# A GroupNorm, attention and convolution kernel: x in 1 MB transfers, the first weights earlier, one aggregation of the statistics

## The chip, the cores and the metric

The kernel runs on the 8 cores of one Trainium2 chip. Each core takes one image of the batch, and the cores exchange nothing. The metric is the device time of the slowest core in microseconds (us). A core has five engines with queues of their own: TensorE (PE in the profile, its weight loads PEld), VectorE (DVE), ScalarE (ACT), GpSimd (POOL) and SyncE (SP), which issues most of the DMA transfers here.

## The reference

Two residual layers on x of shape (8, 128, 128, 128), float32. Cut to what matters:

```python
x = x + L0(_gn(x), w_qkv, w_out, b_out)   # linear attention: softmax of k over all pixels, 4 heads
x = x + L1(_gn(x), weight)                # 3x3 convolution, 128 -> 128 channels

def _gn(v, G=32, eps=1e-5):               # 32 groups of 4 channels
    g = v.reshape(B_, G, C_ // G, H_, W_)
    m = mean(g, axis=(2, 3, 4)); s = var(g, axis=(2, 3, 4))
    return ((g - m) / sqrt(s + eps)).reshape(v.shape)
```

The first normalisation needs the mean and the variance of each group over the whole image, so nothing of the attention's keys can start before all of x has been read.

## The kernel before

On a core, channels lie on the 128 partitions, and the 16384 pixels are 16 blocks of 1024 (b0 to b15, 512 KB each). A row of a block is 4 KB per channel in HBM, and a channel's rows of neighbouring blocks lie side by side. Only the first stage, here called the head, is touched by the change; it ends at the first key product, about 38 us into the span. After it come the 16 blocks of attention, a chain of small products, and the convolution, which fills the rest.

**The loads.** SP issues x as 15 transfers of 512 KB and two halves of 256 KB (L318, L322), then `gmat`, `b_sb` and `wk_raw` (L324, all three counted by one semaphore, `weights_loaded`), then the first three blocks of `x_turned` and the other weights. All are in one queue and are served in that order on each DMA engine.

**The statistics.** DVE makes a `bn_stats` record of each half block (L806). After b12 `fold_early_stats` aggregates the 26 records so far (L794) and writes the result back as one record; after b15 `bn_aggr` (L819) aggregates that and the last 6, and signals `moments_ready`. In between, after b0, b3, b6 and b7, DVE makes the low parts of blocks 0, 2, 4 and 6 (L816), for which it waits on `head_high` of ACT.

**The second moments of x.** For b0 to b12 PE turns the block (`head_turn`, 8 transposes, L362), ACT rounds it or copies it (L615, L621), DVE or POOL takes the low part, and PE multiplies the parts into `cov_ps` (`head_moments`, L374 for split blocks, L371 for the whole blocks 1, 3, 7 and 9). `MOMENTS_AFTER` says which blocks' moments follow which turn in PE's program: after b5 those of 2 and 3, after b7 those of 4 and 5, after b12 those of 9 and 10. A turn also waits until the bank it uses, three blocks back, is free.

**The end of the head.** PE waits for `late_stats`, runs a few products that only keep it busy (`keep_clock`, L380), waits for `weights_loaded` and `moments_ready`, and multiplies the means by `gmat` (L398). DVE makes `dev` and `var_in` (L822, L825), PE multiplies `var_in` (L401), DVE adds eps (L831), POOL takes the power (L1086), ACT scales the key weights (L674), and PE starts the keys (L412) behind the moments of block 11 and some more `keep_clock`. POOL works through points of tile 0 and the low parts of blocks 5, 8, 10, 11 and 12; its `first_power` stands between those of 11 and 12.

Of the kernel before, what the change touches and what calls it, by code (L numbers as in the profile page):

```python
# [28 lines left out]
SUB = HALF // 128  # L29
GRAM = 1 + CH  # L30
TURNED = 3

# [19 lines left out]
DVE_LOWS_AFTER = (0, 3, 6, 7)  # L52
MOMENTS_AFTER = {1: (0,), 2: (1,), 5: (2, 3), 7: (4, 5), 9: (6,), 10: (7,), 11: (8,), 12: (9, 10)}
HEAD_PLACE = 1


STATS_EARLY = 13

# [36 lines left out]
WARM_FIRST, WARM_TURN, WARM_LINK, WARM_CHAIN = 12, 3, 3, 4  # L95
WARM_STATS, WARM_MEAN, WARM_KEYS = (2, 1), 2, 3

# [14 lines left out]
def build(nc, x, x_turned, w_key, w_value, w_query, w_out, b_out, w_top, w_middle, w_bottom, identity, group_mean, head_mask, out):  # L112
# [3 lines left out]
    with ctx:  # L116
        def sb(name, shape, dt=f32):
            return ctx.enter_context(nc.sbuf_tensor(name, shape, dt))

        def sem(name):  # L120
            return ctx.enter_context(nc.semaphore(name))
# [4 lines left out]
        def placed(name, shape, offset, dt=f32):  # L126
# [57 lines left out]
        x_stats = sb("x_stats", [CH, 2 * BLOCKS * 6])  # L184
        early_stats = sb("early_stats", [CH, 6])
        moments = sb("moments", [CH, 2])
# [26 lines left out]
        names = '''ident_loaded weights_loaded conv_weights_loaded chain_weights_loaded zeros_set constants_set  # L213
            head_turned head_high head_copied head_low_dve head_low_pool head_summed lows_taken early_done late_stats tail_high tail_low cov_done weights_step weights_made stats_done moments_ready mean_done mean_taken dev_ready var_in_ready var_done
            var_eps_ready rstd_ready wk_negated wk_ready key_done max_ready exp_ready alpha_ready et_done et_ready gram_done gram_added
# [4 lines left out]
        (ident_loaded, weights_loaded, conv_weights_loaded, chain_weights_loaded, zeros_set, constants_set,  # L220
         head_turned, head_high, head_copied, head_low_dve, head_low_pool, head_summed, lows_taken, early_done, late_stats, tail_high, tail_low, cov_done, weights_step, weights_made, stats_done, moments_ready, mean_done, mean_taken, dev_ready, var_in_ready, var_done,
         var_eps_ready, rstd_ready, wk_negated, wk_ready, key_done, max_ready, exp_ready, alpha_ready, et_done, et_ready, gram_done, gram_added,
# [3 lines left out]
         far_summed, near_summed, lower_spread, spread, origin_added, edge_added) = (sem(n) for n in names)  # L226
        x_loaded = [sem(f"x_loaded{n}") for n in range(BLOCKS + 1)]
        turned_loaded = [sem(f"turned_loaded{n}") for n in range(TURNED)]
# [30 lines left out]
        def block_of(b):  # L259
            return x_flat[:, (1 + b * BLOCK_ROWS) * WIDTH:(1 + (b + 1) * BLOCK_ROWS) * WIDTH]  # L260

        def rows_of(t):
# [53 lines left out]
        def _(sp):  # L316
            for b in range(BLOCKS - 1):
                sp.dma_start(block_of(b), x[:, b * BLOCK:(b + 1) * BLOCK]).then_inc(x_loaded[b], 16)  # L318

            for h in range(2):  # L320
                half = slice(h * HALF, (h + 1) * HALF)
                sp.dma_start(block_of(BLOCKS - 1)[:, half], x[:, (BLOCKS - 1) * BLOCK:][:, half]).then_inc(x_loaded[BLOCKS - 1 + h], 16)  # L322
            for dst, src in ((gmat, group_mean), (b_sb, b_out), (wk_raw, w_key)):
                sp.dma_start(dst[:, :], src).then_inc(weights_loaded, 16)  # L324

# [29 lines left out]
        def _(pe):  # L355
# [8 lines left out]

            def head_moments(b):

                pe.wait_ge(*head_ready(b))
                for i in range(2 * SUB):
                    if b in WHOLE_BLOCKS:
                        pixels = head_copy_of(b)[:, i, :]  # L370
                        last = pe.matmul(cov_ps[:, 0:CH], pixels, pixels, start=(b == 0 and i == 0), stop=False)  # L371
                    else:
                        parts = head_parts[:, SPLIT.index(b) % HEAD_SLOTS, i, :]
                        last = pe.matmul(cov_ps, parts[:, 0:CH], parts, start=(b == 0 and i == 0), stop=False)  # L374
                last.then_inc(head_summed, 1)

            def keep_clock(times, source, place):

                for _ in range(times):
                    pe.matmul(place, source, source, start=True, stop=True)  # L380
# [17 lines left out]
            pe.matmul(stat_ps[:, 0:1], gmat[:, :], moments[:, 0:1], start=True, stop=True).then_inc(mean_done, 1)  # L398
            keep_clock(WARM_MEAN, ident[:, :], warm_ps)
            pe.wait_ge(var_in_ready, 1)  # L400
            pe.matmul(stat_ps[:, 1:2], gmat[:, :], var_in[:, :], start=True, stop=True).then_inc(var_done, 1)  # L401
            head_moments(HEAD_BLOCKS - 2)
            keep_clock(WARM_KEYS, ident[:, :], warm_ps)

# [380 lines left out]
        def _(dve):  # L785
# [4 lines left out]

            def fold_early_stats():
                count = STATS_EARLY * BLOCK // 2
                dve.wait_ge(stats_done, 1)
                then(early_done, 1, dve.bn_aggr(early_stats[:, 1:3], x_stats[:, 0:6 * 2 * STATS_EARLY]))  # L794
                record = x_stats[:, 6 * (2 * STATS_EARLY - 1):6 * 2 * STATS_EARLY]
                for half in range(2):
                    dve.memset(record[:, 3 * half:3 * half + 1], float(count))
                    dve.tensor_copy(record[:, 3 * half + 1:3 * half + 2], early_stats[:, 1:2])
                    last = dve.tensor_scalar(record[:, 3 * half + 2:3 * half + 3], early_stats[:, 2:3], float(count), None, ALU.mult)
                last.then_inc(stats_done, 1)  # L800

            for b in range(BLOCKS):
                for h in range(2):
                    j = 2 * b + h
                    dve.wait_ge(x_loaded[b + h if b == BLOCKS - 1 else b], 16)
                    last = dve.bn_stats(x_stats[:, 6 * j:6 * j + 6], block_of(b)[:, h * HALF:(h + 1) * HALF])  # L806
                    if 0 <= 2 * BLOCKS - 2 - j < len(WARM_STATS):
                        last.then_inc(late_stats, 1)
                if b == STATS_EARLY - 1:
                    last.then_inc(stats_done, 1)  # L810
                    fold_early_stats()
                if b in DVE_LOWS_AFTER:
                    turned = DVE_LOWS[DVE_LOWS_AFTER.index(b)]

                    dve.wait_ge(head_high, SPLIT.index(turned) + 1)
                    dve.tensor_tensor(head_part(turned, 1), head_bank(turned), head_part(turned, 0).bitcast(f32), ALU.subtract).then_inc(head_low_dve, 1)  # L816
            last.then_inc(stats_done, 1)
            dve.wait_ge(stats_done, 3)
            then(moments_ready, 1, dve.bn_aggr(moments[:, :], x_stats[:, 6 * (2 * STATS_EARLY - 1):]))  # L819
            dve.wait_ge(mean_done, 1)  # L820
# [382 lines left out]
```

## Time and profile before

| what | value |
|---|---|
| time, median of 3 runs | 233.44 us (233.31 to 233.88) |
| the profiled execution's own time | 233.98 us |
| its span (slowest core, core 6) | 232.1 us |
| spans of the eight cores | 229.6 to 232.1 us |
| PE busy | 225.4 us, 97% of the span |
| DVE, ACT, POOL busy | 82%, 51%, 38% |
| DMA moved | 26.51 MB, HBM read 17.89 MB |

The span runs from the first to the last instruction of the slowest core; 1.9 us of the time lie outside it. A high busy share of PE does not say that PE sets the time in the head: there its queue holds products that only keep it busy.

### The profile page before, as it was taken

How to read it: one execution, taken by the hardware profiler on the slowest of the kernel's cores; microseconds unless marked ns; L12 is line 12 of the kernel's file. 1: busy time of each engine (PE TensorE's matmuls, PEld its weight loads, DVE VectorE, ACT ScalarE, POOL GpSimd, SP SyncE). 2: the span in 40 equal slices, each digit the busy share in tenths (PEclk: the TensorE clock that was granted, in tenths of full speed). 3: DMA queues.
4: the chain of work that ended last, by engine and by line, in shares of the span. 5: the costliest groups of instructions: out<-in, count | busy, mean ns of one | idle time of the engine just before them, and what ended most of it. 6: DMA issues, size and time to landing. Idle time of an engine off the chain costs nothing.

```text
span 232.1 us, 3570 instructions; the slowest of 8 cores (229.6 to 232.1 us)
## 1 busy us (share of the span) xinstructions
PE 225.4 (97%) x1336; PEld 187.8 (81%) x1336; DVE 189.9 (82%) x271; ACT 118.9 (51%) x201; POOL 89.0 (38%) x55
## 2 busy tenths in 40 slices
PE   8899998999999999999999999999999999999993
PEld 8799996587688688689988877878778787787993
DVE  0699981899999899889458888899999999996554
ACT  2377781656676357769056444837372535231221
POOL 1179995100000000000439980799999930000000
PEclk9999999999999999999999999999999999999999
DMA  5999996022342342340000000404004040422422
GB/s 145 263 325 330 313 319 205 7 91 95 122 154 91 129 144 94 110 163 3 1 0 3 0 0 20 165 0 179 3 0 184 0 181 0 181 95 90 181 92 91
DMA packets 8321, 26.51 MB, mean 114 GB/s; under 512 B 1008, under 2 KB 3056, under 8 KB 7408
## 3 DMA queue, kind: packets, MB, share of 16 engines
q1 hardware_dynamic: 7888, 26.09, 32.9%
q10 hardware_dynamic: 416, 0.20, 0.3%
q8 instruction: 11, 0.18, 0.3%
q14 instruction: 6, 0.05, 0.1%
HBM read 17.89 MB, written 8.39 MB: 113 GB/s over the span
## 4 chain that ended last, share of the span: by engine, by line
PE 54%; issue 25%; SPq 8%; DMA 6%; DVE 2%; POOL 1%; ACT 1%; DVEq 0%; POOLq 0%; ACTq 0%
PE psum L559 15%; PE psum L565 15%; PE psum L560 15%; DMA wk_raw<-in_w_key 6%; SPq L318 4%; PE psum L412 3%; SPq L324 3%; PE psum L439 2%; PE psum L424 1%; DVE space L840 1%; POOL pool_sums L1103 1%; SPq L322 1%; PE psum L520 1%; PE psum L534 1%; PE psum L523 1%
## 5 line engine op out<-in xcount | busy, mean ns | idle before, releaser
L559 PE MATMUL psum<-win_hi,wc_hi 128*128 128x512 f32 (+1 forms) x162 | 60.3, 378 | 0.0
L560 PE MATMUL psum<-win_lo,wc_hi 128*128 128x512 f32 (+1 forms) x162 | 59.3, 372 | 0.0
L565 PE MATMUL psum<-win_hi,wc_lo 128*128 128x512 f32 (+1 forms) x162 | 42.8, 372 | 0.0
L901 DVE TENSOR_TENSOR win_lo<-points,win_hi 128x1024 fp32r<-128x1024 f32 x24 | 38.2, 1596 | 1.9 <-ACT win_hi L650 1.3
L560 PEld LDWEIGHTS psum<-win_lo,wc_hi 128*128 128x128 f32 x162 | 30.7, 189 | 6.1
L559 PEld LDWEIGHTS psum<-win_hi,wc_hi 128*128 128x128 f32 x162 | 30.5, 188 | 6.1 <-issue 0.2
L1103 POOL TENSOR_TENSOR pool_sums<-x_all 128x1024 f32<-128x1024 f32 x4 | 10.4, 2606 | 63.6 <-issue 53.6
L565 PEld LDWEIGHTS psum<-win_hi,wc_lo 128*128 128x128 f32 x162 | 28.9, 189 | 6.0
L650 ACT ACTIVATE win_hi<-points 128x1024 fp32r<-128x1024 f32 x24 | 25.3, 1059 | 16.4 <-PE psum L565 16.4
L439 PE MATMUL psum<-space 128*128 128x129 f32 x256 | 31.3, 274 | 0.0
L439 PEld LDWEIGHTS psum<-space 128*128 128x128 f32 x256 | 29.8, 191 | 0.2 <-issue 0.2
L412 PE MATMUL psum<-x_all,wk_now 128*128 128x512 f32 x64 | 29.9, 593 | 0.0
L637 ACT ACTIVATE space<-psum 128x512 f32<-128x512 f32 x32 | 17.3, 595 | 21.1 <-PE psum L424 21.1
L840 DVE TENSOR_SCALAR_CACHE_REDUCE space<-psum,neg_max 128x1024 f32<-128x1024 f32 x16 | 20.5, 1284 | 8.6 <-PE psum L412 8.5
L806 DVE BATCH_NORM_STATS2 x_stats<-x_all 128x6 f32<-128x512 f32 x32 | 19.7, 679 | 7.2 <-DMA x_all<-in_x 7.1
L424 PEld LDWEIGHTS psum<-ident,space 128*128 128x128 f32 x128 | 14.7, 141 | 8.2 <-issue 6.9
L627 ACT ACTIVATE space<-psum,neg_max 128x1024 f32<-128x1024 f32 x16 | 17.9, 1116 | 4.5 <-DVE space L840 4.5
L412 PEld LDWEIGHTS psum<-x_all,wk_now 128*128 128x128 f32 x64 | 11.0, 190 | 8.1 <-issue 8.1
L424 PE MATMUL psum<-ident,space 128*128 128x128 f32 x128 | 16.8, 274 | 0.2 <-ACT space L637 0.2
L1038 DVE TENSOR_TENSOR stage<-stage,far_sum 128x1024 f32<-128x1024 f32 (+1 forms) x9 | 15.4, 1712 | 0.0
L1125 POOL TENSOR_TENSOR points<-points,x_all 128x1024 f32<-128x1024 f32 x4 | 10.6, 2640 | 10.4 <-ACT points L597 9.0
L1037 DVE SCALAR_TENSOR_TENSOR stage<-far_sum,stage 128x1024 f32<-128x1024 f32 (+1 forms) x9 | 14.3, 1591 | 0.1
(158 smaller groups left out, 348.3 us busy)
## 6 DMA issues: line engine op xcount, KB each, us to landing
space<-in_x_turned SPq DMA_DIRECT2D x16, 516.0 KB, 3.2
x_all<-in_x SPq DMA_DIRECT2D x15, 512.0 KB, 14.9
out<-stage SPq DMA_DIRECT2D x7, 1024.0 KB, 3.9
x_all<-in_x SPq DMA_DIRECT2D x2, 256.0 KB, 19.6
out<-stage SPq DMA_DIRECT2D x1, 512.0 KB, 4.4
out<-stage SPq DMA_DIRECT2D x1, 256.0 KB, 2.2
base<-in_w_top SPq DMA_DIRECT2D x1, 192.0 KB, 11.6
dve_sums<-in_w_middle SPq DMA_DIRECT2D x1, 192.0 KB, 11.1
```

The source lines that it names most:

```text
L412: last = pe.matmul(place, wk_now[:, :], block_of(b)[:, half], start=True, stop=True)
L424: last = pe.transpose(et_banks[h][:, i * 128:(i + 1) * 128], e_block[:, b % 2, at:at + 128], ident[:, :])
L439: last = pe.matmul(gram_ps, et[:, b % 2, n, :], xt[:, b % TURNED, n, :], start=(n == 0), stop=(n == 2 * SUB - 1))
L559: pe.matmul(place, wc_hi[:, i, w], hi, start=(c == 0), stop=False)
L560: pe.matmul(place, wc_hi[:, i, w], lo, start=False, stop=False)
L565: last = pe.matmul(place, wc_lo[:, i, w], win_hi[t % 2][:, i, quads, dx:dx + WIDTH], start=False, stop=(c == KSIZE - 1))
L627: act.activation(e_block[:, b % 2, :], key_ps[b % 2], ACT.Exp, bias=neg_max[:, b + 1:b + 2], scale=-1.0).then_inc(exp_ready, 1)
L637: act.activation(et[:, b % 2, SUB * h:SUB * (h + 1), :], et_banks[h].rearrange("n (s c) -> n s c", c=CH), ACT.Identity).then_inc(et_ready, 1)
L650: act.activation(inner(pair_of(win_hi[t % 2], pair)), pair_of(points_of(t), pair), ACT.Identity).then_inc(win_hi_ready, 1)
L806: last = dve.bn_stats(x_stats[:, 6 * j:6 * j + 6], block_of(b)[:, h * HALF:(h + 1) * HALF])
L840: dve.tensor_scalar(e_block[:, b % 2, :], key_ps[b % 2], 1.0, neg_max[:, b:b + 1], ALU.mult, ALU.min, accum_out=neg_max[:, b + 1:b + 2]).t ...
L901: dve.tensor_tensor(lo, pair_of(points_of(t), pair), hi.bitcast(f32), ALU.subtract).then_inc(win_lo_ready, 1)
```

## The change

Four edits. SP loads b3 to b12 in five transfers of 1 MB, two blocks each, with one semaphore for both blocks. The three first weights are issued ahead of b13 instead of after b15. `fold_early_stats` goes, and one `bn_aggr` reads all 32 records. On PE the moments of block 10 leave their place after the turn of b12: half of them stand between the product of the means and the product of the variances, in place of two `keep_clock` products, and half after the latter; `keep_clock` before the means falls from 2 and 1 to 0 and 1, and the one before the keys from 3 to 1.

```diff
+LOADS = ((0, 1), (1, 2), (2, 3), (3, 5), (5, 7), (7, 9), (9, 11), (11, 13), (13, 14), (14, 15))
+FIRST_WEIGHTS_AFTER = 13
-MOMENTS_AFTER = {1: (0,), 2: (1,), 5: (2, 3), 7: (4, 5), 9: (6,), 10: (7,), 11: (8,), 12: (9, 10)}
+MOMENTS_AFTER = {1: (0,), 2: (1,), 5: (2, 3), 7: (4, 5), 9: (6,), 10: (7,), 11: (8,), 12: (9,)}
-STATS_EARLY = 13
-WARM_STATS, WARM_MEAN, WARM_KEYS = (2, 1), 2, 3
+WARM_STATS, WARM_KEYS = (0, 1), 1
...
-        x_loaded = [sem(f"x_loaded{n}") for n in range(BLOCKS + 1)]
+        x_loaded = [signal for begin, end in LOADS for signal in (end - begin) * [sem(f"x_loaded{begin}")]]
+        x_loaded += [sem(f"x_loaded_half{n}") for n in range(2)]
...
-            for b in range(BLOCKS - 1):
-                sp.dma_start(block_of(b), x[:, b * BLOCK:(b + 1) * BLOCK]).then_inc(x_loaded[b], 16)
+            for begin, end in LOADS:
+                sp.dma_start(blocks_of(begin, end), x[:, begin * BLOCK:end * BLOCK]).then_inc(x_loaded[begin], 16)
+                if end == FIRST_WEIGHTS_AFTER:
+                    for dst, src in ((gmat, group_mean), (b_sb, b_out), (wk_raw, w_key)):
+                        sp.dma_start(dst[:, :], src).then_inc(weights_loaded, 16)
...
-            for dst, src in ((gmat, group_mean), (b_sb, b_out), (wk_raw, w_key)):
-                sp.dma_start(dst[:, :], src).then_inc(weights_loaded, 16)
...
-            def head_moments(b):
+            def head_moments(b, begin=0, end=2 * SUB):
...
-                for i in range(2 * SUB):
+                for i in range(begin, end):
...
-                last.then_inc(head_summed, 1)
+                if end == 2 * SUB:
+                    last.then_inc(head_summed, 1)
...
-            keep_clock(WARM_MEAN, ident[:, :], warm_ps)
+            head_moments(HEAD_BLOCKS - 3, 0, SUB)
             pe.wait_ge(var_in_ready, 1)
             pe.matmul(stat_ps[:, 1:2], gmat[:, :], var_in[:, :], start=True, stop=True).then_inc(var_done, 1)
+            head_moments(HEAD_BLOCKS - 3, SUB, 2 * SUB)
             head_moments(HEAD_BLOCKS - 2)
...
-                if b == STATS_EARLY - 1:
-                    last.then_inc(stats_done, 1)
-                    fold_early_stats()
...
-            dve.wait_ge(stats_done, 3)
-            then(moments_ready, 1, dve.bn_aggr(moments[:, :], x_stats[:, 6 * (2 * STATS_EARLY - 1):]))
+            dve.wait_ge(stats_done, 1)
+            then(moments_ready, 1, dve.bn_aggr(moments[:, :], x_stats[:, :]))
```

## Rows read from the trace of the kernel before

**Rows 1.** Chain that ended last, core 6: start us, us, what.

```profile
20.52 15.04 DMA wk_raw<-in_w_key
35.60 0.40 PE psum L398 x2
36.62 0.38 PE psum L401 x2
38.73 1.73 PE psum L412 x4
```

**Rows 2.** DVE in order of time, core 6: start, us, instructions, idle before.

```profile
21.51 1.21 DVE L816 TENSOR_TENSOR head_parts<-psum,head_parts 128x1024 fp32r<-128x1024 f32 x1
22.64 6.20 DVE L806 BATCH_NORM_STATS2 x_stats<-x_all 128x6 f32<-128x512 f32 x10
28.87 0.86 DVE L794 BATCH_NORM_AGGREGATE early_stats<-x_stats 128x2 f32<-128x156 f32 x1
30.04 3.65 DVE L806 BATCH_NORM_STATS2 x_stats<-x_all 128x6 f32<-128x512 f32 x6
33.72 0.34 DVE L819 BATCH_NORM_AGGREGATE moments<-x_stats 128x2 f32<-128x42 f32 x1
36.10 0.16 DVE L822 TENSOR_TENSOR dev<-moments,psum 128x1 f32<-128x1 f32 x1 [2.04 <-PE psum L398]
37.04 0.16 DVE L831 TENSOR_SCALAR var_eps<-psum 128x1 f32<-128x1 f32 x1 [0.29 <-PE psum L401]
```

**Rows 3.** The same view of DVE on core 0.

```profile
34.88 0.15 DVE L822 TENSOR_TENSOR dev<-moments,psum 128x1 f32<-128x1 f32 x1 [0.72 <-PE psum L398]
```

**Rows 4.** Spans of cores, mean granted clock.

```profile
core 0: 230.8 us, clock 1.000
core 6: 232.1 us, clock 1.000
```

**Rows 5.** PE in order of time, core 6.

```profile
13.90 2.78 PE L362 MATMUL psum<-ident,x_all 128*128 128x128 f32 x24
16.44 1.19 PE L374 MATMUL psum<-head_parts 128*128 128x256 f32 x8
17.47 1.95 PE L371 MATMUL psum<-head_copy 128*128 128x128 f32 x16
19.26 2.17 PE L362 MATMUL psum<-ident,x_all 128*128 128x128 f32 x16
31.23 1.95 PE L371 MATMUL psum<-head_copy 128*128 128x128 f32 x16
32.94 1.20 PE L374 MATMUL psum<-head_parts 128*128 128x256 f32 x8
33.98 0.83 PE L380 MATMUL psum<-ident 128*128 128x128 f32 x6
```

**Rows 6.** SP's issues of b6 and of b15's second half, core 6: start, us.

```profile
4.79 0.57 SPq L318 DMA_DIRECT2D x_all<-in_x  x1
13.41 0.51 SPq L322 DMA_DIRECT2D x_all<-in_x  x1
```

**Rows 7.** Their transfers: count, KB, us from issue to landing.

```profile
x_all<-in_x SPq DMA_DIRECT2D x1, 512.0 KB, 12.7
x_all<-in_x SPq DMA_DIRECT2D x1, 256.0 KB, 19.2
```

**Rows 8.** Stretches of core 6: last columns clock, DMA share, GB/s.

```profile
9.00:29.00 20.00, 19.47 (x172) 19.00 (x171) 19.19 (x29) 13.78 (x16) 16.86 (x10) 1.00 1.00 321
32.00:34.00 2.00, 2.00 (x20) 2.00 (x19) 1.97 (x4) 1.80 (x3) 2.00 (x2) 1.00 0.98 337
```

**Rows 9.** The same stretches of core 7.

```profile
9.00:29.00 20.00, 20.00 (x179) 20.00 (x180) 19.33 (x35) 14.44 (x18) 18.20 (x11) 1.00 0.99 322
32.00:34.00 2.00, 1.80 (x16) 1.64 (x15) 1.29 (x5) 0.94 (x2) 1.51 (x1) 1.00 1.00 362
```

**Rows 10.** DMA queue of core 6, 9 to 29 us: packets, MB, share of 16 engines.

```profile
DMA packets 1799, 6.43 MB, mean 321 GB/s; under 512 B 197, under 2 KB 197, under 8 KB 1798
q1 hardware_dynamic: 1798, 6.41, 100.2%
```

**Rows 11.** The same queue, 144 to 150 us: one store of 1 MB.

```profile
q1 hardware_dynamic: 144, 1.05, 42.8%
```

**Rows 12.** ACT's DMA queue over the whole span, core 6.

```profile
q10 hardware_dynamic: 416, 0.20, 0.3%
```

**Rows 13.** POOL in order of time, core 6.

```profile
30.17 4.72 POOL L1082 TENSOR_TENSOR head_parts<-head_copy,head_parts 128x1024 fp32r<-128x1024 f32 x2
```

More of the change, by code:

```diff
@@ L184, in build @@
         x_stats = sb("x_stats", [CH, 2 * BLOCKS * 6])
-        early_stats = sb("early_stats", [CH, 6])
         moments = sb("moments", [CH, 2])
@@ L213, in build @@
         names = '''ident_loaded weights_loaded conv_weights_loaded chain_weights_loaded zeros_set constants_set
-            head_turned head_high head_copied head_low_dve head_low_pool head_summed lows_taken early_done late_stats tail_high tail_low cov_done weights_step weights_made stats_done moments_ready mean_done mean_taken dev_ready var_in_ready var_done
+            head_turned head_high head_copied head_low_dve head_low_pool head_summed lows_taken late_stats tail_high tail_low cov_done weights_step weights_made stats_done moments_ready mean_done mean_taken dev_ready var_in_ready var_done
             var_eps_ready rstd_ready wk_negated wk_ready key_done max_ready exp_ready alpha_ready et_done et_ready gram_done gram_added
@@ L220, in build @@
         (ident_loaded, weights_loaded, conv_weights_loaded, chain_weights_loaded, zeros_set, constants_set,
-         head_turned, head_high, head_copied, head_low_dve, head_low_pool, head_summed, lows_taken, early_done, late_stats, tail_high, tail_low, cov_done, weights_step, weights_made, stats_done, moments_ready, mean_done, mean_taken, dev_ready, var_in_ready, var_done,
+         head_turned, head_high, head_copied, head_low_dve, head_low_pool, head_summed, lows_taken, late_stats, tail_high, tail_low, cov_done, weights_step, weights_made, stats_done, moments_ready, mean_done, mean_taken, dev_ready, var_in_ready, var_done,
          var_eps_ready, rstd_ready, wk_negated, wk_ready, key_done, max_ready, exp_ready, alpha_ready, et_done, et_ready, gram_done, gram_added,
@@ L260, in block_of, with blocks_of @@
             return x_flat[:, (1 + b * BLOCK_ROWS) * WIDTH:(1 + (b + 1) * BLOCK_ROWS) * WIDTH]
+        def blocks_of(begin, end):
+            return x_flat[:, (1 + begin * BLOCK_ROWS) * WIDTH:(1 + end * BLOCK_ROWS) * WIDTH]
         def rows_of(t):
@@ L788, in then @@
                 dve.wait_ge(signal, value)
[L791 to L799, printed above, removed]
-                last.then_inc(stats_done, 1)
             for b in range(BLOCKS):
@@ L808, in _ @@
                         last.then_inc(late_stats, 1)
-                if b == STATS_EARLY - 1:
-                    last.then_inc(stats_done, 1)
-                    fold_early_stats()
                 if b in DVE_LOWS_AFTER:
```

## The prediction, as it was put on record

> **What bounds the kernel now.** I read first the chain of work that ended last, on core 6, the slowest core. The reader is to see that it runs through the head on a transfer: `wk_raw` is issued at 20.52 and lands at 35.56, and the product of the means starts at 35.60 [rows 1]. Call that start M. Then I read DVE beside it: its last aggregation ends at 33.72 + 0.34 = 34.06 and DVE then idles 2.04 us until PE has multiplied [rows 2]. So here 1.5 us pass between the finished moments and M, and the last step that ends is the landing of the weights.
>
> Second, the other cores. On core 0 `dev` starts at 34.88 and the span is 230.8, 195.9 us later; on core 6 it starts at 36.10 and the span is 232.1, 196.0 later [rows 2 to 4]. All behind `dev` is rigid, so the head's delay goes into the time one to one, and the core whose M is latest sets it. Core 0 waits only 0.72 us for PE, most of it the product itself: there the weights cost next to nothing, and M lies near 34.88 - 0.50 = 34.4 (0.50 is 36.10 - 35.60 on core 6).
>
> Third, PE in order of time. On core 6 it turns and multiplies with hardly a gap from 13.90 to 33.98 and runs `keep_clock` up to 34.8 [rows 5]. So without the weights M could not lie before 34.8 on core 6: PE and DVE (34.1) are close behind the transfer, and behind DVE are the loads, whose last half lands at 13.41 + 19.2 = 32.6 [rows 6, 7], 0.4 us before DVE takes it up at 30.04 + 3.65 x 5/6 = 33.1 [rows 2]. Four things lie within 1.5 us of each other; a gain in one meets the next.
>
> **The change part by part.** All times are core 6's.
>
> *Weights ahead of b13.* They land with b12 or soon after, far ahead of M, and the wait of 35.60 - 34.8 = 0.8 us beyond PE's own end goes. What it costs is that b13 to b15 come later by the time that 256 rows of 512 bytes and 128 of 4 bytes take, 24 per DMA engine. Below, by bytes alone: 128.5 KB at 321 GB/s is 0.4 us. Above, what the same three took behind x: 35.56 - 32.6 = 2.9 us. The nearest row is ACT's queue, mostly such small rows: 416 packets in 0.3% of 16 x 232 us, 27 ns each [rows 12]; 24 of them are 0.6 us, which I take.
>
> *1 MB transfers: what they win.* A row becomes 8 KB. Blocks 3 to 12 move 5.24 MB, 16.3 us at 321 GB/s. Below: nothing, since the DMA engines are full all that time (share 1.00) [rows 8] and the bytes stay; no row shows a long row to be slower, so I exclude a loss. Above, by the stores, whose rows are 8 KB: 128 packets in 42.8% of 16 x 6 us, 321 ns each [rows 11], against 1601 packets of 4 KB in 100.2% of 16 x 20 us, 200 ns each [rows 10]; two short rows cost 79 ns more than one long one, 40 times per engine: 3.2 us. Between them: cores 6 and 7 together read 643 GB/s while both load x in rows 64 KB apart, and 337 + 362 = 699 at 32 to 34 us, when what they load lies mostly side by side in HBM [rows 8, 9]. A longer run of neighbouring bytes is the nearest thing to that: 16.3 x (1 - 643/699) = 1.3 us. I take 1.3 and spread it evenly over the ten blocks.
>
> *1 MB transfers: what they cost.* Block 5 can be turned only when 6 has landed too. b6 landed at 4.79 + 12.7 = 17.5 [rows 6, 7]; four tenths of 1.3 earlier is 17.0. PE began the turn of b5 at 13.90 + 2 x 0.85 = 15.6 (three turns in 16.44 - 13.90) [rows 5], so it now stands for 1.4 us. Behind it on PE are the moments of 2 and 3 and the turns of 6 and 7: b6's turn starts at 19.26 + 1.4 = 20.7 and ends at 21.5, ACT rounds it until 22.6, and DVE, which waits for that, starts the low part of block 6 at 22.65 instead of 21.51. DVE has waited earlier as well, for b4 ahead of b3, but that wait is swallowed by this one.
>
> The Trainium skill (DMA: Bandwidth & Descriptors, Why a DMA increments its semaphore by 16 and not by 1) has a rule that speaks against this edit: only the full count of 16 says that a transfer's data are there, as each engine adds its own share. By that rule b5 waits for all of 5 and 6. If instead b5 could be used as soon as its own rows were in, DVE would end 1.15 us earlier and the sum below would be about 232.1.
>
> *One aggregation.* The fold goes: 30.04 - 28.87 = 1.17 us. The last aggregation grows from 42 to 192 values: 156 took 0.86 and 42 took 0.34 [rows 2], so 4.6 ns a value and 1.02 us, 0.68 more, all of it on the path.
>
> *The sum on DVE.* From 22.64 to 33.69 DVE did 18 records and the fold, so the records alone take 9.88. After: 22.65 + 1.13 (22.64 - 21.51) + 9.88 = 33.66, aggregation at 33.69, done at 34.7, M = 34.75. The last half of b15 lands at 32.6 + 0.6 - 1.3 = 31.9 and is wanted at 33.66 - 0.6 = 33.06, so it has 1.1 us of cover; beyond that every us is paid.
>
> *The sum on PE.* The moments of 9 ended at 32.94 [rows 5]; 1.4 later is 34.34, less a little that the turn of b7 used to wait. The moments of 10 (33.98 - 32.94 = 1.04) are out of the way and one `keep_clock` product (0.83 / 3, at most 0.28) remains: 34.6. PE is ready just before DVE.
>
> *Block 10's halves.* Between the two products lie 36.62 - 35.60 = 1.02 us [rows 1]; the first product's 0.25 and half the moments, 0.52, fit. If PE had no such gap the half would cost 0.52. From the second product to the keys PE took 38.73 - 36.62 = 2.11; now 0.38 + 0.52 + 1.06 + 0.22 = 2.18, 0.07 more. POOL's power is covered likewise: the low part of 11 ended at 34.89 [rows 13] and moves by about 0.8 with the copy of b5, to 35.7, while `var_eps` comes 1.6 us after M (37.20 - 35.60) [rows 1, 2], at 36.35; if that cover of 0.6 went, POOL would hold the keys. SP's issues are fewer, and the later ones wait for room in the queue as before.
>
> *Total.* 233.98 - 35.60 + 34.75 + 0.07 = 233.2. That is 0.8 below the profiled execution, but only 0.24 (0.1%) below the median, 233.44. The median's M, by the same rigid tail, lies near 35.60 - 0.54 = 35.06. I do not take the 0.54 off the forecast too: core 6's excess is the wait that the change removes, and cores 0 and 6 start alike without it.
>
> **The rivals.** About 0.3% (0.7 us) is what a measurement of this kernel can tell from no change: 232.74 to 234.14.
>
> *Faster: long rows load much faster.* If they go as the stores do (3.2 us), b6 is there at 16.2, PE stands for 0.6 instead of 1.4, and M falls by 0.8 to about 34.0: 232.5. It counts as faster from M below 34.3, so from b6 landing before about 16.5. For it: the stores [rows 11]. Against it: the DMA engines of both cores of a pair are full and together read no more than 699 GB/s [rows 8, 9], which a longer row does not raise. The Trainium skill (DMA: Bandwidth & Descriptors, Rules for kernel authors) stands beside this one: at least 1 MiB per DMA for the most bandwidth. Here a queue that never runs dry already gives 321 GB/s with 512 KB each.
>
> *Slower: the weights hold up the end of x.* One mechanism: small rows ahead of b13 and no faster loads. The last half then lands at 32.6 + 2.9 = 35.5, and 0.06 + 0.69 (a record) + 1.05 later M is 37.3: 235.8; with half of it, 1.5, M is 35.9: 234.4. It decides from where that half lands after 33.1, and makes the kernel slower than the median's bound once M passes 35.7, a landing after 33.9. For it: the 2.9 us [rows 1, 7]; the sum of the bytes ahead of the last record grows. Against it: the same slow engine delayed the weights before, so part of it is only moved.
>
> *The change does not do what it says.* If in the median run no core waits for weights, as core 0 does not [rows 3], the removed wait is worth nothing there; then PE's and DVE's ends alone count, and those move from about 34.8 to 34.75. That too ends within 0.3% and is in the forecast's case.
>
> **How the numbers follow.** The forecast (M from 34.3 to 35.6, 232.75 to 234.1) has 0.43, since two unsure terms of either sign lie on it. Faster 0.34: the store's rows and a shorter list of work on PE (1.04 + 0.55 less) and DVE (0.5 less) speak for it. Slower 0.23. The range goes from 232.2, somewhat below the store's price, to 234.7, the weights at about 1.8 us with no faster loads; about 2 in 10 is left out.
>
> **What would show it.** In the profile after: no wait of PE or ACT for `wk_raw`; a wait of PE for x of about 1.4 us before the turn of b5, near 17.0; no L794; one aggregation of about 1.02 us that ends at 34.7 on a late core; `dev` 0.6 us behind it; the tail still 196.0 us long. A DVE that waits for b13 to b15 would show the slower rival, a rate well above 321 GB/s from 12 to 27 us the faster one. The prediction is wrong if the long rows move the loads by more than 2 us or not at all.

## The result and the profile after

The changed kernel takes 235.81 us (median of 4 runs, 235.16 to 236.56), the kernel before beside it 233.58 us: a ratio of 1.0081, 95% interval 1.0041 to 1.012. It is slower by 2.2 us, and the forecast of 233.2 and its range (to 234.7) are both missed. The profiled run took 236.33 us. Its span is 233.4 us and 2.9 us lie outside it; the other three runs have 1.8 us outside, as the kernel before has 1.9. The section on why the prediction was wrong comes back to that extra us. Four executions in a slow state (237.86, 263.59, 264.68 and 264.70 us, the last three with one die at a granted clock of 0.82 to 0.86) are left out of all counts and medians.

The spans of the cores, with their mean granted clock, stand against [rows 4]:

```profile
core 0: 231.3 us, clock 0.999
core 2: 233.2 us, clock 0.994
core 4: 233.4 us, clock 0.989
core 6: 231.7 us, clock 0.996
```

First the head. DVE in order of time on core 4, the slowest core, answers to [rows 2]:

```profile
31.61 2.47 DVE L802 BATCH_NORM_STATS2 x_stats<-x_all 128x6 f32<-128x512 f32 x4 [0.76 <-DMA x_all<-in_x]
34.12 1.02 DVE L812 BATCH_NORM_AGGREGATE moments<-x_stats 128x2 f32<-128x192 f32 x1
35.76 0.15 DVE L815 TENSOR_TENSOR dev<-moments,psum 128x1 f32<-128x1 f32 x1 [0.61 <-PE psum L404]
```

The early aggregation is gone, the last one takes the 1.02 us that were forecast, nothing waits for `wk_raw`, and `dev` comes 0.6 us behind the aggregation. DVE waited 0.76 us for b14. `dev` starts at 35.76 here and at 35.78 on core 6, where it was 36.10 before. So the head of the slowest cores is not later than before, and yet the kernel is slower: the loss lies behind `dev`.

The time from `dev` to the end of the span was 195.9 to 196.4 us on all cores before. Now it is 195.9, 197.1, 198.1, 196.0, 197.6, 197.7, 195.9 and 197.5 on cores 0 to 7. The extra has two places.

**The clock.** PE in order of time on core 4 (start, us, instructions, idle before):

```profile
33.88 0.39 PE L386 MATMUL psum<-ident 128*128 128x128 f32 x2
35.29 0.35 PE L404 MATMUL psum<-moments,gmat 128*128 128x1 f32 x2 [1.02 <-DVE moments L812]
36.52 2.35 PE L379 MATMUL psum<-head_parts 128*128 128x256 f32 x12
38.67 0.63 PE L386 MATMUL psum<-ident 128*128 128x128 f32 x2
39.09 4.37 PE L419 MATMUL psum<-x_all,wk_now 128*128 128x512 f32 x8
```

The same lines on core 0:

```profile
36.15 1.68 PE L379 MATMUL psum<-head_parts 128*128 128x256 f32 x12
37.67 0.38 PE L386 MATMUL psum<-ident 128*128 128x128 f32 x2
37.89 3.60 PE L419 MATMUL psum<-x_all,wk_now 128*128 128x512 f32 x8
```

On core 4 the same twelve products take 2.35 us instead of 1.68, and the eight key products 4.37 instead of 3.60. The granted clock of core 4 by stretches (after the busy times: clock, DMA share, GB/s) says why:

```profile
34.00:36.00 2.00, 0.98 (x9) 0.81 (x7) 1.35 (x5) 1.22 (x2) 1.41 (x1) 1.00 0.89 278
36.00:38.00 2.00, 1.95 (x13) 1.74 (x13) 0.56 (x4) 0.40 (x1) 1.06 (x2) 0.80 0.99 321
38.00:40.00 2.00, 2.00 (x9) 1.48 (x8) 0.00 (x0) 0.00 (x0) 2.00 (x2) 0.50 0.25 79
40.00:42.00 2.00, 2.00 (x5) 0.85 (x4) 0.22 (x1) 0.00 (x0) 1.05 (x1) 0.84 0.00 1
```

TensorE fell from the full level (2.4 GHz) to the lower one (1.2 GHz) for between 3 and 4 us, soon after it had stood for 1.02 us ahead of the means' product. From `dev` to the key products of the fourth block core 4 takes 14.3 us and core 0 12.7.

**The last store.** On cores 1, 2, 5 and 7 all work up to the last matmul is on time, and then the last store, SP's 128 KB, takes 3.4, 4.3, 3.9 and 3.8 us to land instead of 2.2 to 2.5 on all cores of before. Core 2's DMA from 228 to 236 us: the rate in slices of 0.2 us, the queue of instruction loads, the last store.

```profile
GB/s 0 0 261 394 317 292 307 279 272 269 149 0 5 10 10 20 20 23 20 23 20 10 0 0 0 0 0 0 0 0 0 0 0 0 0 0 0 0 0 0
q8 instruction: 1, 0.02, 1.5%
out<-stage SPq DMA_DIRECT2D x1, 128.0 KB, 4.3
```

Core 0's, in the same stretch:

```profile
GB/s 0 0 0 159 333 323 343 313 292 277 287 264 33 0 0 0 0 0 0 0 0 0 0 0 0 0 82 0 0 0 0 0 0 0 0 0 0 0 0 0
q8 instruction: 1, 0.02, 1.0%
out<-stage SPq DMA_DIRECT2D x1, 128.0 KB, 2.2
```

And core 2's in the kernel before, from 227 to 233 us, where the stretch has no load of instructions:

```profile
DMA packets 816, 0.52 MB, mean 87 GB/s; under 512 B 48, under 2 KB 816, under 8 KB 816
out<-stage SPq DMA_DIRECT2D x1, 128.0 KB, 2.4
```

One packet of 16 KB of instructions falls in each stretch of after. On core 0 it comes alone, at 233.2, behind the stores. On core 2 it comes at 228.6, when the stores have just begun, and takes 1.9 us (1.5% of 16 engines in 8 us). Most of the stores' rows land meanwhile at the usual rate, and then a rest trickles in at 5 to 23 GB/s for 2 us more. The stretch of core 2 from 230.5 us, when the load has ended, to 232.4 us shows what that rest is:

```profile
DMA packets 50, 0.03 MB, mean 17 GB/s; under 512 B 3, under 2 KB 50, under 8 KB 50
q1 hardware_dynamic: 33, 0.02, 4.9%
q10 hardware_dynamic: 17, 0.01, 1.5%
```

These 50 are a sixteenth of the stores' 816 packets, and together they are busy for 6.4% of 16 engines, which is one engine without a pause. So the load went first on one of the 16 DMA engines, and that engine's share of the stores came behind it, packet by packet. (The trace does not name a packet's engine; this is read from the count and the share.) In the kernel before this load came at 222.6 to 225.2 on all cores.

### The profile page after: what moved, and what is told of

It reads as the page before. It is cut to its first block, busy times and chain, and to the rows that moved or that the text cites. A ratio compares the mean times of both kernels' runs of the same rounds, so it can differ in the third digit from the quotient of the medians.

```text
span 233.4 us, 3534 instructions; the slowest of 8 cores (230.0 to 233.4 us)
## 1 busy us (share of the span) xinstructions
PE 225.4 (97%) x1324; PEld 187.4 (80%) x1324; DVE 189.2 (81%) x264; ACT 118.9 (51%) x201; POOL 89.0 (38%) x55
## 4 chain that ended last, share of the span: by engine, by line
PE 57%; issue 25%; DMA 10%; SPq 3%; DVE 2%; POOL 1%; DVEq 0%; ACT 0%; POOLq 0%; ACTq 0%
PE psum L566 15%; PE psum L572 15%; PE psum L567 15%; DMA x_all<-in_x 10%; PE psum L419 5%; SPq L322 3%; PE psum L446 2%; PE psum L431 2%; PE psum L379 1%; DVE x_stats L802 1%; POOL pool_sums L1096 1%; PE psum L527 1%; SPq L325 1%; PE psum L541 1%; PE psum L530 1%
## 5 line engine op out<-in xcount | busy, mean ns | idle before, releaser
L446 PE MATMUL psum<-space 128*128 128x129 f32 x256 | 31.3, 274 | 0.0
L419 PE MATMUL psum<-x_all,wk_now 128*128 128x512 f32 x64 | 30.7, 605 | 0.0
L431 PE MATMUL psum<-ident,space 128*128 128x128 f32 x128 | 16.8, 274 | 0.1
L622 ACT ACTIVATE head_parts<-psum 128x1024 fp32r<-128x1024 f32 x9 | 9.2, 1027 | 10.5 <-PE psum L367 10.5
```

Of the source, the lines that this page charges most:

```text
L419: last = pe.matmul(place, wk_now[:, :], block_of(b)[:, half], start=True, stop=True)
L431: last = pe.transpose(et_banks[h][:, i * 128:(i + 1) * 128], e_block[:, b % 2, at:at + 128], ident[:, :])
L446: last = pe.matmul(gram_ps, et[:, b % 2, n, :], xt[:, b % TURNED, n, :], start=(n == 0), stop=(n == 2 * SUB - 1))
```

## The experiments

Twelve kernels, each compared with the kernel before on the same chip.

**1. The cut products put back.** `keep_clock`'s products in their old number, ahead of the means and the keys.

```diff
-WARM_STATS, WARM_KEYS = (0, 1), 1
+WARM_STATS, WARM_KEYS = (3, 2), 3
```

> The changed kernel with the six clock products that it cut put back: three ahead of and behind the last statistics each (3 and 2, in place of 0 and 1) and three ahead of the keys (in place of 1), so TensorE again has 1336 matmul records. Theory: two things made the changed kernel late behind dev, the clock (0.80 and 0.50 granted in 36 to 40 us on core 4, after TensorE had been idle 1.02 us ahead of the means' product), and one load of 16 KB of instructions that falls on the last store of cores 1, 2, 5 and 7, because TensorE's program is 24 records shorter. Both would be gone: granted clock 1.00 in 36 to 42 us on every core, last store of 2.1 to 2.5 us everywhere, span minus dev 195.9 to 196.1 on every core (195.9 to 198.1 in the changed kernel), time 233.2 to 233.8. Rival, the new order of the transfers is what costs: the tails stay up to 198 and the time at 235 to 236.

234.06 us, ratio 1.001 (0.9976 to 1.0043). All last stores take 2.2 or 2.3 us and the load of instructions is back at 223.8 to 227.5. The transfers are those of the changed kernel, so they are not what makes it slower. The clock was not cured everywhere: `late_stats` signals the 30th and 31st records, not the last, so on core 2 all products were through before the last record, and TensorE stood longer than before. Core 2, PE and then its clock:

```profile
36.11 0.35 PE L404 MATMUL psum<-moments,gmat 128*128 128x1 f32 x2 [1.68 <-DVE moments L812]
36.33 0.81 PE L379 MATMUL psum<-head_parts 128*128 128x256 f32 x4
```

```profile
36.00:38.00 2.00, 1.89 (x10) 1.66 (x11) 0.81 (x6) 0.00 (x0) 0.04 (x1) 0.70 0.96 315
```

Its tail is 197.7 us; on the other cores it is 196.4, 0.4 more than expected, since the three products ahead of the keys stand in PE's way (from `dev` to the first key 2.94 us instead of 2.50). This is also the only one of the ten executions whose slowest core has a mean clock under 0.996.

**2. The number alone.** Six products more behind block 0's turn, none at the means.

```diff
-WARM_FIRST, WARM_TURN, WARM_LINK, WARM_CHAIN = 12, 3, 3, 4
+WARM_FIRST, WARM_TURN, WARM_LINK, WARM_CHAIN = 12, 9, 3, 4
```

> The changed kernel with six clock products more at a place that has no part in the means: nine behind block 0's turn in place of three, where TensorE then waits 0.8 us for VectorE anyway. The count of TensorE's instructions is that of the kernel before, the gap ahead of the means' product stays. If the place of the instruction load is a matter of the count, the last store takes 2.1 to 2.5 us on all cores and the load comes near 223 us again; if the clock is a matter of the gap, some late core still shows a granted clock under 1.00 in 36 to 42 us and a tail of 197 to 198. Time 233.3 to 235.3, by whether the slowest core is among them. If the late store has another cause, four cores or so keep a last store of 3.4 to 4.3 us and the time stays at 235 to 236.

235.49 us, ratio 1.0041 (1.0003 to 1.008); the profiled execution took 233.39. In it the load of instructions is back at 223.1 to 224.6 on all eight cores, and all last stores take 2.2 or 2.3 us:

```profile
q8 instruction: 1, 0.02, 1.4%
out<-stage SPq DMA_DIRECT2D x1, 512.0 KB, 4.6
```

(core 2, 222 to 226 us: the load now falls beside an earlier store, which nobody waits for at the end). Only TensorE's program was edited, so the place of this load follows the length of that program, and with it goes the late store. All tails of the profile are 195.9 to 196.0 with a clock of 1.00 from 34 to 42 us. The slower executions have no trace, but the mean granted clock of each core is on record for every execution. In the seven that took 234.63 us or more the slowest core has 0.989 to 0.993; in the other three it has 0.996 or more. In the traces of programs of this length a core whose clock fell once within its work has 0.993, and the others of such a trace have 0.996 or more. So the count cured the late store, and the gap still let the clock fall in seven of ten executions; where in them it fell, no trace shows.

**3. The cut alone, on the kernel before.**

```diff
-WARM_STATS, WARM_MEAN, WARM_KEYS = (2, 1), 2, 3
+WARM_STATS, WARM_MEAN, WARM_KEYS = (0, 1), 0, 1
```

> The kernel before with the changed kernel's cut of clock products alone (0 and 1 at the last statistics, none behind the means' product, 1 ahead of the keys: six fewer). Loads, weights, aggregations and block 10 stay. Theory: the loss comes with this part. The instruction load falls on the last store of about half of the cores (3.4 to 4.3 us, tails 197 to 198) and, where TensorE is idle ahead of the means' product, the granted clock falls under 1.00 in 36 to 42 us. Time 235 to 236. Rival, the cut of products costs nothing: tails 195.9 to 196.0 on all cores and a time of 233.0 to 233.6, 0 to 0.3 under the kernel before.

236.52 us, ratio 1.01 (1.0067 to 1.0133): this part alone is as slow as the whole change. Last stores of 3.8 to 4.0 us on cores 0, 2, 3 and 6, and a clock under 1.00 on cores 0, 3, 4 and 6. Core 0, PE and its clock:

```profile
34.51 0.38 PE L398 MATMUL psum<-moments,gmat 128*128 128x1 f32 x2 [1.45 <-DMA wk_raw<-in_w_key]
35.77 2.00 PE L374 MATMUL psum<-head_parts 128*128 128x256 f32 x8
```

```profile
36.00:38.00 2.00, 2.00 (x11) 2.00 (x11) 0.10 (x1) 0.40 (x1) 1.82 (x2) 0.50 0.74 225
38.00:40.00 2.00, 2.00 (x5) 0.94 (x5) 0.00 (x0) 0.00 (x0) 2.00 (x2) 0.69 0.20 64
```

Tails reach 199.2 us, where a core has both.

**4. The transfers alone, on the kernel before.** 1 MB for b3 to b12 and the weights ahead of b13, as in the change's diff.

> The kernel before with the changed kernel's transfers alone: x in 1 MB for blocks 3 to 12, first weights behind block 12. Two aggregations, all clock products and block 10 whole stay. By the prediction's terms the wait for wk_raw (landing at 34.3 to 35.6) goes, and the means' product follows VectorE, which ends near 34.2 to 34.9 on late cores with the small aggregation of 0.34 us: the largest dev stays near 35.0 or 35.5, tails 195.9 to 196.1 on all cores, time 232.9 to 233.6. Rival, the loads bring the late last store: tails of 197 to 198 on some cores and 235 to 236.

233.99 us, ratio 0.9985 (0.9952 to 1.0018). All tails are 195.9 us. The largest `dev` is 36.15, not 35.0 to 35.5: on the late cores DVE's moments are ready at 35.1, but PE, which works there without a gap from 30 us on, is through with its products only at 35.7. The wait for `wk_raw` is gone and PE has taken its place.

**5. The gap filled.** Three products behind the 31st record and four behind the last, eight in all as before.

```diff
-WARM_STATS, WARM_KEYS = (0, 1), 1
+WARM_STATS, WARM_KEYS = (3, 4), 1
...
-                pe.wait_ge(late_stats, n + 1)
+                pe.wait_ge(*((late_stats, 1), (stats_done, 1))[n])
...
-                    if 0 <= 2 * BLOCKS - 2 - j < len(WARM_STATS):
+                    if j == 2 * BLOCKS - 2:
```

> The changed kernel with the gap ahead of the means' product filled: three clock products behind the 31st statistics and four behind the 32nd (the last), one ahead of the keys; eight in all, the number of the kernel before. In the changed kernel core 4's TensorE is idle for 1.02 us there and its granted clock then falls to 0.50; with the products put back at other places it was idle 1.68 us on core 2 and fell too. Theory: with the gap filled the granted clock stays 1.00 in 36 to 42 us on every core, the last store takes 2.1 to 2.5 us, span minus dev is 195.9 to 196.1 everywhere, and the times lie close together at 233.4 to 233.9 instead of 233.4 to 236.1. Rival, the clock falls for another reason than the gap: times still reach up to 236, with a core under 1.00 in the profile.

234.01 us, ratio 1.0002 (0.9981 to 1.0024), and its twelve executions lie between 233.86 and 234.56. All tails are 195.9 to 196.0, the clock is 1.00, the last stores take 2.2 or 2.3 us, and in none of the twelve executions has any core a mean clock under 0.997. So the changed kernel with the eight products back is as fast as the kernel before. What is left is the products' own price. Core 5, PE and DVE:

```profile
34.15 1.73 PE L386 MATMUL psum<-ident 128*128 128x128 f32 x14
35.71 0.28 PE L404 MATMUL psum<-moments,gmat 128*128 128x1 f32 x2
```

```profile
33.53 1.02 DVE L812 BATCH_NORM_AGGREGATE moments<-x_stats 128x2 f32<-128x192 f32 x1
36.10 0.15 DVE L815 TENSOR_TENSOR dev<-moments,psum 128x1 f32<-128x1 f32 x1 [1.55 <-PE psum L404]
```

The moments are ready at 34.55 and the seven products hold the means' product back to 35.71.

**6. The fold put back into it.** The early aggregation and its fold as in the kernel before, one product behind the last record (`WARM_STATS` 3 and 1), `WARM_TURN` 6 for the count.

> The kernel of the filled gap with the early aggregation and its fold put back (so that the last aggregation takes 0.34 us and not 1.02; three clock products behind the 31st statistics, one behind the last). If VectorE has slack for the fold of 1.17 us in its waits for blocks 14 and 15 (0.29 to 1.11 us in the changed kernel), dev comes 0.2 to 0.7 us earlier on late cores and the time is 232.9 to 233.5; if VectorE has no slack on the slowest core, the last statistics come 1.2 us later, dev 0.5 us later, and the time is 233.9 to 234.4. Clock and last store as with the filled gap.

233.88 us, ratio 0.9998 (0.9971 to 1.0024): no difference to one aggregation. Core 0, DVE:

```profile
30.06 0.86 DVE L805 BATCH_NORM_AGGREGATE early_stats<-x_stats 128x2 f32<-128x156 f32 x1
34.17 1.33 DVE L817 BATCH_NORM_STATS2 x_stats<-x_all 128x6 f32<-128x512 f32 x2 [0.48 <-DMA x_all<-in_x]
35.53 0.34 DVE L830 BATCH_NORM_AGGREGATE moments<-x_stats 128x2 f32<-128x42 f32 x1
```

The fold holds DVE from 30.06 to 31.22; the aggregation is 0.68 shorter. The two prices cancel within what can be measured. One of its eleven executions (235.57 us) has a slowest core with a mean clock of 0.991.

**7. Fewer products at the start, on the kernel before.** The count of the changed kernel, with the means' products left alone.

```diff
-WARM_FIRST, WARM_TURN, WARM_LINK, WARM_CHAIN = 12, 3, 3, 4
+WARM_FIRST, WARM_TURN, WARM_LINK, WARM_CHAIN = 9, 0, 3, 4
```

> The kernel before with six clock products fewer at its very beginning (9 in place of 12 ahead of block 0, none in place of 3 behind it), so that TensorE's program has the count of the changed kernel and the gap ahead of the means' product is filled as before. If the load of instructions falls by count, the last store of some cores takes 3.4 to 4.3 us, their tails are 197.0 to 198.0 with a granted clock of 1.00 in 34 to 42 us, and the time is 234.5 to 235.8. If the late store goes with the gap or the clock, all tails are 195.9 to 196.1 and the time 233.3 to 234.0. A clock that falls in the first 15 us would show as a later dev, apart from both.

236.79 us, ratio 1.0112 (1.0074 to 1.015). The late store is there on cores 0, 3 and 7 (4.2, 3.7 and 4.1 us). Core 0's clock was full around the means, and its tail is still 197.8 us:

```profile
36.00:38.00 2.00, 1.92 (x17) 1.73 (x16) 0.72 (x6) 0.48 (x2) 0.77 (x1) 1.00 0.89 313
38.00:40.00 2.00, 2.00 (x16) 1.76 (x16) 0.16 (x1) 0.40 (x1) 1.75 (x2) 1.00 0.48 164
```

```profile
q8 instruction: 1, 0.02, 0.6%
out<-stage SPq DMA_DIRECT2D x1, 128.0 KB, 4.2
```

The early cut cost something else too: cores 0 and 7 fell to the lower clock within the first 10 us, and `dev` came at 37.1 and 37.5 there, at 36.1 or earlier on the other six. Core 0 from 9 to 12 us:

```profile
9.00:12.00 3.00, 3.00 (x15) 3.00 (x15) 3.00 (x5) 1.02 (x1) 0.69 (x1) 0.50 0.96 302
```

On core 4 of the same run PE stood for 1.42 us ahead of the means and the clock stayed at 1.00:

```profile
35.62 0.38 PE L398 MATMUL psum<-moments,gmat 128*128 128x1 f32 x2 [1.42 <-DMA wk_raw<-in_w_key]
```

An idle TensorE there is a risk of the lower clock, not a certainty.

**8. x in 512 KB, otherwise the filled gap.** `LOADS` one block each.

> The kernel of the filled gap with x in 512 KB transfers for blocks 0 to 14 and the first weights still ahead of block 13. By the prediction's term the 1 MB transfers win 1.3 us (0 to 3.2) for the end of x, so without them blocks 13 to 15 would land 1.3 us later, dev would be about 36.5 on late cores and the time 234.8. Rival, the 1 MB transfers win nothing: block 15 lands at 32 to 33.5 as with them, blocks 4 to 12 land one by one, and the time is 233.3 to 233.8.

234.78 us, ratio 1.004 (1.0026 to 1.0055), 0.8 above the filled gap. On the mean of the eight cores the last half of b15 lands at 33.1 us, and at 31.9 with 1 MB: 1.3 us, the size that was forecast. On the latest core, which sets the time, it is 34.7 against 32.6, 2.1 us. Both are from one profile each. From 31 us on core 6's DVE waits for x twice:

```profile
31.46 1.92 DVE L802 BATCH_NORM_STATS2 x_stats<-x_all 128x6 f32<-128x512 f32 x3 [1.20 <-DMA x_all<-in_x]
34.68 0.69 DVE L802 BATCH_NORM_STATS2 x_stats<-x_all 128x6 f32<-128x512 f32 x1 [1.29 <-DMA x_all<-in_x]
```

So the 1 MB transfers do win what the prediction hoped for, and the filled gap hid part of it behind its products.

**9 and 10. The gap filled with less.** Kernel 9 puts the first half of block 10's moments ahead of the means' product and one `keep_clock` product before that; kernel 10 keeps the change's order with two products behind the last record. Products behind block 0's turn (`WARM_TURN` 9 and 8) hold the count in both. The diffs are against kernel 5, the filled gap.

Kernel 9:

```diff
-WARM_STATS, WARM_KEYS = (3, 4), 1
+WARM_STATS, WARM_KEYS = (1, 0), 1
...
+            head_moments(HEAD_BLOCKS - 3, 0, SUB)
             pe.wait_ge(weights_loaded, 16 * 3)
             pe.wait_ge(moments_ready, 1)
...
-            head_moments(HEAD_BLOCKS - 3, 0, SUB)
+            head_moments(HEAD_BLOCKS - 3, SUB, 2 * SUB)
             pe.wait_ge(var_in_ready, 1)
...
-            head_moments(HEAD_BLOCKS - 3, SUB, 2 * SUB)
```

Kernel 10:

```diff
-WARM_STATS, WARM_KEYS = (3, 4), 1
+WARM_STATS, WARM_KEYS = (0, 2), 1
```

> The kernel of the filled gap, filled with work that has to be done anyway: the first half of block 10's moments stands ahead of the means' product, the second half between it and the variance product, with one clock product behind the 31st statistics, none behind the last and one ahead of the keys; six products more behind block 0's turn hold the count. In the kernel of the filled gap core 5's moments were ready at 34.55 us and the seven products held the means' product back to 35.71. Here TensorE is through at some 34.95 (34.15, a product of 0.22 and a half of 0.6). If that was the limit, the largest dev falls from 36.1 to 35.3 to 35.7, and the time from 234.0 to 233.2 to 233.6, with a granted clock of 1.00 throughout. Rival, a gap of some 0.5 us that stays on late cores is enough for the clock to fall in some executions: times spread up to 235 and more.

> The kernel of the filled gap with two clock products behind the last statistics in place of three and four (five more behind block 0's turn hold the count). They fill some 0.4 of the 1.0 us gap. If the overrun was the limit, the largest dev is 35.3 to 35.8 and the time 233.2 to 233.7; if the gap that is left lets the clock fall, times reach 235 and some core shows a granted clock under 1.00 in 36 to 42 us.

233.89 us, ratio 0.9987 (0.9959 to 1.0015), and 233.76 us, ratio 0.999 (0.9956 to 1.0024): the lowest times, 233.06 and 233.04, are 0.8 below the lowest of the filled gap, but the medians are not. What was feared for kernel 10 came true in part: in four of its twelve executions, of 234.0 to 235.9 us, the slowest core has a mean clock of 0.992 or 0.993, and in two of kernel 9's. In kernel 10's profile (233.34 us) the largest `dev` is 35.52 and the clock 1.00. Kernel 9's (235.2 us) has a largest `dev` of 37.49 on core 1, and the reason is at another place than the rival said. PE, then the clock:

```profile
17.67 0.55 PE L367 MATMUL psum<-ident,x_all 128*128 128x128 f32 x3 [2.09 <-DMA x_all<-in_x]
```

```profile
18.00:21.00 3.00, 3.00 (x18) 3.00 (x17) 3.00 (x5) 1.94 (x2) 1.12 (x2) 0.58 1.01 336
```

This is the wait for the second pair of blocks. Here it was 2.09 us long, the lower clock followed, and the head ended late.

**11. The weights last.** Kernel 10 with `gmat`, `b_sb` and `wk_raw` behind b15 again.

> The kernel of two products with the first weights behind the halves of block 15, as the kernel before has them. By the prediction's terms the weights ahead of block 13 cost the end of x 0.6 us (0.4 to 2.9), and behind it wk_raw lands last. So here blocks 13 to 15 land 0.4 to 0.8 us earlier, wk_raw at 33.5 to 35.5, and TensorE waits for it ahead of the means' product on late cores: a time of 233.2 to 234.2, 0 to 0.5 over the kernel of two products, and a longer gap with a clock that may fall. Rival, moving the weights changes nothing: the same dev within 0.2 us on the late cores.

233.38 us, ratio 0.998 (0.9945 to 1.0015). On the mean of the eight cores the last half of b15 lands at 31.4 us, against 32.1 in kernel 10: 0.6 earlier, again from one profile each. `wk_raw` lands at 31.3 to 33.1, ahead of the moments, so nothing waits for it. Once x comes in 1 MB, the weights can stay last. This is the lowest median of all, 0.5 below the kernel before beside it (233.91), but the interval takes in no change. Two of its twelve executions (234.71 and 235.99 us) have a slowest core with a mean clock of 0.993.

**12. Short again.** Kernel 10 without the products that held the count.

```diff
-WARM_STATS, WARM_KEYS = (0, 2), 1
+WARM_STATS, WARM_KEYS = (0, 2), 0
-WARM_FIRST, WARM_TURN, WARM_LINK, WARM_CHAIN = 12, 8, 3, 4
+WARM_FIRST, WARM_TURN, WARM_LINK, WARM_CHAIN = 12, 3, 3, 4
```

> The kernel of two products without the six products that held TensorE's count (three behind block 0's turn instead of eight, none ahead of the keys instead of one): TensorE's program is as short as the changed kernel's, 1324 matmul records, and the gap ahead of the means' product is filled as far as with two products, whose clock stayed at 1.00 in the profile. This sets the instruction load's price apart from the clock's on the changed kernel. If the count alone moves the load onto the last store, three to five cores have a last store of 3.4 to 4.3 us and a tail of 197.0 to 198.0 with a granted clock of 1.00 in 34 to 42 us, no execution is under 234.0, and the median is 234.6 to 235.3, against 233.8 for the kernel of two products. If the late store needs the fallen clock or the gap, all last stores take 2.1 to 2.5 us and the median is 233.3 to 233.8.

234.83 us, ratio 1.0063 (1.0036 to 1.0091); kernel 10's ratio was 0.999. Cores 0, 3 and 4 have last stores of 4.1, 4.1 and 3.7 us and tails of 197.7, 197.7 and 197.3; the other five have 2.2 or 2.3 and 195.8. Core 0, its clock and then its DMA (the rate from 226 to 234 us in slices of 0.2 us):

```profile
36.00:38.00 2.00, 2.00 (x12) 1.47 (x11) 0.00 (x0) 0.40 (x1) 2.00 (x2) 1.00 0.77 247
```

```profile
GB/s 0 0 0 0 0 0 0 0 26 287 297 333 292 387 277 266 271 105 10 10 10 20 26 20 23 20 20 3 0 0 0 0 0 0 0 0 0 0 0 0
q8 instruction: 1, 0.02, 0.7%
out<-stage SPq DMA_DIRECT2D x1, 128.0 KB, 4.1
```

The clock is full and the late store is there by the count alone, with the same trickle. One execution, 234.08, came close to 234.0, none went under it.

## Why the prediction was wrong

**The step that failed** is the sentence "All behind `dev` is rigid, so the head's delay goes into the time one to one". It was read from a kernel whose tails agree to 0.2 us on seven cores, and it held for edits that leave TensorE's program as long as it is and TensorE busy. This change does neither. The prediction counted the cut of `keep_clock` only as time saved on PE (0.55 us ahead of the means); what the products paid for was not in the sum, nor in any rival. Experiment 3 shows that the cut alone gives the loss, and 2, 5 and 12 that it has two separate parts: against the kernel before, the gap filled at the old length gives a ratio of 1.0002 (5), the gap alone 1.0041 (2), the short program alone 1.0063 (12, where the gap is filled in part) and both together 1.0081 (the change).

- The load of instructions. TensorE's program is 24 matmul and weight-load records shorter, and its last 16 KB are fetched 3 to 12 us later, on some cores in the middle of the last store. Price: 1.2 to 2.1 us of the store's landing and of the tail on the cores hit; in each of the four profiles of a short program (after, experiments 3, 7 and 12) three or four of the eight cores are hit. On the others, where the profile has it, the load starts 1.7 to 2.1 us behind the core's last instruction, and it may cost something there too: in seven of the 25 executions of these four kernels 2.2 to 2.9 us lie outside the span of the slowest core, in none of the 187 of the other kernels more than 1.93. No run sets that part apart. The Trainium skill (Runtime: NRT & Kernel Launch, Instruction fetch mechanics) says that instructions come in blocks of 16 KiB over a DMA queue of the engine's own and that crossing a boundary is mostly hidden. The 16 KB agree with the rows here; hidden it is not where a store that ends the kernel is under way.
- The clock. A TensorE that stands for 1.0 to 1.7 us ahead of the means' product is, in some executions, granted the lower clock behind it: 1.6 us on core 4 of after. In the profiles seven cores stood there for 1.0 us or more, and three of them fell (1.02, 1.45 and 1.68 us; not after 1.10, 1.19, 1.38 and 1.42). In experiment 3 three more fell behind two shorter stands, of 0.5 to 0.8 us ahead of the means and 0.6 us ahead of the variances. In no profile of a kernel that fills the gap, wholly or in part, did a core fall there. The lower clock is granted behind idle stretches and not where products fill them: 0.50 on core 4 of after, 1.00 on all cores of experiment 5. The Trainium skill (TensorE: Matmul & The Clock Gate, Part 1) has the rule in a clause: "the default state is throttled, and activity releases the throttle". The rows agree in direction, though not every idle stretch was followed by a fall.

The kernel before is not free of the fallen clock. In 15 of its 92 executions beside the experiments the slowest core has a mean clock of 0.989 to 0.993; nine of the 15 took 235.8 us or more, and none of the other 77 over 234.8. No trace shows where those fell. By the same count it was seven of ten in experiment 2, which leaves the gap open, and none of twelve in experiment 5, which fills it. So the change did not bring the risk in, it made it much more frequent.

**The head** was nearly as forecast, but not by the forecast's numbers. M was to be 34.75 on core 6; it was 35.31 there and 35.29 on core 4. The aggregation takes 1.02 us, as forecast, but the sum on DVE had the edit win 1.17 - 0.68 = 0.49 us, and experiment 6 shows no difference to the fold. `dev` 0.6 us behind it: as forecast. The 1 MB transfers: 1.3 us was taken between 0 and 3.2; experiment 8 has 1.3 on the mean of the cores and 2.1 between the latest. The weights: 0.6 was taken; experiment 11 has 0.6. The end of x was put at 31.9 us and came at 33.1 on core 6 of after (31.1 to 33.1 on the eight cores); the 1.1 us of cover was not there for b14, for which DVE waited 0.29 to 1.11 us on cores 0, 1, 4 and 6. This term was mis-sized too, but it moves M by some 0.5 us only. The wait of PE before b5 was put at 1.4 us near 17.0; on core 0 it was 1.1 near 16.8 and in one execution of experiment 9 it was 2.09, with the clock behind it.

Of the rivals, the slower one named 235.8 us, and 235.81 was measured; that is luck, as its mechanism did not happen. It had the last half of b15 land at 35.5, and it landed at 33.1 or earlier. The sign that the prediction named for it, a DVE that waits for b13 to b15, did show, so the sign was too weak: DVE also waits when x comes as early as this. With a tail of 195.95 and 1.8 us outside the span, the M of 35.29 would have given 35.29 + 0.47 + 195.95 + 1.8 = 233.5, well in the range. The rest of the 235.8 lies behind `dev`.

Open: why the load of instructions falls on some cores in the last store and on others, with the same program, 3 us and more later; and what decides whether an idle TensorE loses its clock (1.42 us without a fall, 1.02 us with one). The move of block 10 was not run by itself.

## What to carry to other kernels

A tail that looks rigid is so for the program it was read from: when a change alters the number of an engine's instructions, look at where that engine's 16 KB loads fall, above all beside the last store, and compare at an equal count. Products that only keep TensorE busy were not idle time to be saved here; before cutting them, find the longest wait that would then stand in their place. And try the parts alone: here the three edits of the data flow were worth nothing or a little, and the one that looked free cost all of it.

## What the runs showed of the hardware

A single 16 KB packet of instructions made a 128 KB store land 1.2 to 2.1 us later: one DMA engine's share of the stores came behind it, at 5 to 26 GB/s. On one core, in the same program, the load's place differed by 3 us and more from its neighbours. x in 1 MB transfers ended 1.3 us sooner than in 512 KB on the mean of eight cores, with the DMA engines full in both cases (a share of 0.97 to 1.01 from 9 to 29 us on cores 0, 4 and 6). And fewer products in the first 8 us left two cores at half clock until 15 us; their `dev` came 1.0 and 1.4 us after the latest of the other six.
